# Two graph layers on one core: the products with W1 and W2 taken after the sums over A, first four rows side by side

### Which function is being tuned?

```python
# x: 8192x128, A: 8192x8192, W1, W2: 128x128, b1, b2: 128, all float32
h = relu(A @ (x @ W1) + b1)
h = relu(A @ (h @ W2) + b2)
y = x + h
out = (y - mean(y, -1)) / sqrt(var(y, -1) + 1e-5)
```

### What was edited?

In the first layer x itself is the weight: s = A x is summed, copied from PSUM to SBUF, and then four float32 products of 128x128 per row make s W1 with the features on the free axis, onto a bank that ScalarE has filled with b1. In the second layer the weight is h, and in the closing stage u = A h of a row, completed in SBUF, is multiplied by W2 in the same way onto a bank filled with b2; the result lies as it is stored, so the transposes are gone. VectorE adds x in an operation of its own after the product. The first four rows go column by column, four rows to a column, into four PSUM banks, with the first layer only; x is loaded and split as their columns come. The last row's normalising and its store are divided between two engines.

```diff
-AHEAD = [Ahead(0, "z", 0, 1), ...
+FIRST = 4
-def row_plan(phase, blocks):
+def row_plan(r, blocks):
-    known = GROUP * phase
+    known = r - r % GROUP
+    fresh = range(known - (FIRST if known == FIRST else GROUP), known)
-    again = [(AGAIN, q, kb) for q in range(phase) for kb in range(known - GROUP, known)]
+    again = [(AGAIN, q, kb) for q in range(r % GROUP, known, GROUP) for kb in fresh]
...
+        first_rows = [(LAYER1, r, kb) for kb in range(blocks - GROUP) for r in range(FIRST)]
+        first_rows += [(LAYER1, r, kb) for r in range(FIRST) for kb in range(blocks - GROUP, blocks)]
...
-        one = psum("one", [P, 2, BLOCK])
+        one = psum("one", [P, FIRST, BLOCK])
-        small = psum("small", [P, 2, BLOCK])
+        small = psum("small", [P, BLOCK])
...
 # SyncE
-            x_follows = {1: 1, 3: 2}
-            x_follows.update({2 * kb - 2: kb for kb in range(3, blocks)})
-            load_x(0)
+            sp.dma_start(side[:, 0, :HALF * P], x_n[0, :, :HALF * P]).then_inc(x_half_in, 16)
+            sp.dma_start(a_raw[:, 0, 0, :], a_t[0, :, 0, :]).then_inc(a_half_in, 16)
+            sp.dma_start(a_raw[:, 0, 1, :], a_t[0, :, 1, :]).then_inc(a_in[0], 16)
+            sp.dma_start(side[:, 0, HALF * P:], x_n[0, :, HALF * P:]).then_inc(x_in[0], 16)
+            x_follows = {FIRST * CHUNKS * (kb - 1) + 2: kb for kb in range(1, blocks - 1)}
...
 # ScalarE
+            def seed_b1(r):
...
+                nc.scalar.copy(small[:, :].rearrange("p (t d) -> p t d", d=D),
+                               b1_sb[:, :].unsqueeze(1).broadcast_to([P, TILES, D])).then_inc(b1_seeded, 1)
-            def seed(w):
...
-                nc.scalar.copy(again[:, w % 2, :], side[:, w, :]).then_inc(seeded, 1)
+            def seed_b2(w):
...
+                    nc.scalar.copy(tiles, b2_sb[:, :].unsqueeze(1).broadcast_to(list(tiles.shape)))\
+                        .then_inc(b2_seeded, 1)
...
 # VectorE
+            def take_s(r):
...
+                nc.vector.tensor_copy(s_sb[:, :], one[:, r % FIRST, :]).then_inc(s_made, 1)
-            def add_x(w):
+            def complete(w):
                 dve.wait_ge(a_used, row_ends(w))
...
-                nc.vector.tensor_tensor(side[:, w, :], again[:, w % 2, :], x_again[:, w, :], ALU.max)\
-                    .then_inc(residual_made, 1)
+                    nc.vector.tensor_tensor(side[:, w, k], again[:, w % 2, k], side[:, w, k], ALU.add)\
+                        .then_inc(u_made, 1)
+            def add_x(w, pairs):
+                for pair in pairs:
+                    dve.wait_ge(out_summed, w + 1 + (pair if w == last_row else 0))
...
+                    nc.vector.scalar_tensor_tensor(
+                        out=residual_pair(w, pair).rearrange("p (f b) -> p f b", b=2), in0=by_turns(out_bank(w, pair)),
+                        scalar=0.0, in1=by_turns(x_again[:, w, pair * 2 * D:(pair + 1) * 2 * D]),
+                        op0=ALU.max, op1=ALU.add).then_inc(residual_made, 1)
...
 # TensorE
-            def sum_y(kb):
...
-                    last = nc.tensor.matmul(bank_of_y(kb, t)[:, t * D:(t + 1) * D], side[:, kb, t * P:(t + 1) * P],
-                                            w1_sb[:, :], start=True, stop=True)
-            def sum_z(r):
+            def sum_h(r):
+                pe.wait_ge(b1_seeded, r + 1)
+                pe.wait_ge(s_made, r + 1)
                 for t in range(TILES):
-                    last = nc.tensor.matmul(small[:, 0, t * D:(t + 1) * D], h1[:, t * P:(t + 1) * P],
-                                            w2_sb[:, :], start=True, stop=True)
+                    last = nc.tensor.matmul(small[:, t * D:(t + 1) * D], s_sb[:, t * P:(t + 1) * P], w1_sb[:, :],
+                                            start=False, stop=True, skip_group_check=True)
-            def turn(w):
...
-                    last = nc.tensor.transpose(pairs(w)[:, t // 2, t % 2, :], side[:, w, t * P:(t + 1) * P], id_sb[:, :])
+            def sum_out(w):
...
+                    last = nc.tensor.matmul(out_bank(w, pair)[:, at:at + D], side[:, w, t * P:(t + 1) * P],
+                                            w2_sb[:, :], start=False, stop=True, skip_group_check=True)
...
             for w, i in plan.order:
...
                 if w >= 1 and i == (2 if w == 1 else 1):
-                    turn(w - 1)
-            turn(last_row)
+                    sum_out(w - 1)
+            sum_out(last_row)
```

More of the change, by code:

```diff
@@ L20 @@
 GROUP = 2
+FIRST = 4
 ALIGN = 32
 ALONE = 2
-FILLERS = 5
+FILLERS = 7
 EPS = 1e-5
@@ L34 @@
 Ahead = namedtuple("Ahead", "row where column freed_by")
-AHEAD = [Ahead(0, "z", 0, 1), Ahead(1, "z", 2, 3), Ahead(5, "y", 0, 3), Ahead(9, "y", 4, 7), Ahead(13, "y", 8, 11)]
-KEPT = {(0, 0): ("z", 4), (0, 1): ("z", 6), (1, 0): ("z", 8), (1, 1): ("z", 10)}
+AHEAD = [Ahead(0, "h", 0, 1), Ahead(1, "h", 2, 3), Ahead(5, "x", 0, 3), Ahead(9, "x", 4, 7), Ahead(13, "x", 8, 11)]
+KEPT = {(0, 0): ("h", 4), (0, 1): ("h", 6), (1, 0): ("h", 8), (1, 1): ("h", 10)}
 BEHIND = 14
-def row_plan(phase, blocks):
-    known = GROUP * phase
+def row_plan(r, blocks):
+    known = r - r % GROUP
+    fresh = range(known - (FIRST if known == FIRST else GROUP), known)
     own, ahead = list(range(known, known + GROUP)), list(range(known + GROUP, blocks))
-    single = [(LAYER1, None, kb) for kb in (ahead[:-1] + own + ahead[-1:] if phase else own + ahead)]
-    again = [(AGAIN, q, kb) for q in range(phase) for kb in range(known - GROUP, known)]
-    fused = [(FUSED, None, kb) for kb in range(known)]
+    single = [(LAYER1, r, kb) for kb in ahead[:-1] + own + ahead[-1:]]
+    again = [(AGAIN, q, kb) for q in range(r % GROUP, known, GROUP) for kb in fresh]
+    fused = [(FUSED, r, kb) for kb in range(known)]
     begin = single[:-2][:2]
     light = begin + again + single[len(begin):-2]
-    paired = len(light) - (ALONE if GROUP * (phase + 1) == blocks else 0)
+    paired = len(light) - (ALONE if known + GROUP == blocks else 0)
     plan, used = [], 0
@@ L65, in __init__ @@
         self.blocks = blocks
[L66 to L71, removed]
+        self.chunks = []
+        first_rows = [(LAYER1, r, kb) for kb in range(blocks - GROUP) for r in range(FIRST)]
+        first_rows += [(LAYER1, r, kb) for r in range(FIRST) for kb in range(blocks - GROUP, blocks)]
+        for kind, r, kb in first_rows:
+            for half in range(CHUNKS):
+                self.chunks.append(Chunk(kind, r, kb, half, [("one", r)], None, r == 0 and kb == 0))
+        for r in range(FIRST, blocks):
+            for kind, of, kb in row_plan(r, blocks):
                 sums = {LAYER1: [("one", r)], FUSED: [("one", r), ("two", r)],
-                        AGAIN: [("again", phase, of)]}[kind]
+                        AGAIN: [("again", r - r % GROUP, of)]}[kind]
                 for half in range(CHUNKS):
@@ L77, in __init__ @@
                         home = KEPT[kb - (blocks - GROUP), half]
-                    self.chunks.append(Chunk(kind, of, kb, half, sums, home, r == 0 and kb == 0))
+                    self.chunks.append(Chunk(kind, of, kb, half, sums, home, False))
         self.closing = len(self.chunks)
-        self.row_begins.append(self.closing)
         self.order = []
@@ L116, in __init__ @@
             seen.add(s[-1])
+        self.row_of_last = {self.last["one", r]: r for r in range(blocks)}
+        self.column_begins = {min(n for n, c in enumerate(self.chunks) if c.kb == kb and not c.native)
+                              for kb in range(blocks)}
+        self.x_split_at = {FIRST * CHUNKS * (kb - 1) + 4: kb for kb in range(1, blocks - 1)}
+        self.x_split_at[FIRST * CHUNKS * (blocks - 3) + 6] = blocks - 1
         self.last_of_column = {c.kb: n for n, c in enumerate(self.chunks) if ("one", blocks - 1) in c.sums}
@@ L123, in __init__ @@
                 n += 1
-            assert self.row_begins[-2] < n < self.closing
+            assert self.last["one", blocks - 2] < n < self.closing
             self.ahead_at[n] = a
@@ L144, in __init__, with gnn_kernel @@
             self.made[n] = split
-def gnn_kernel(nc, a_t, x_t, w1, b1, w2, b2, ident, out):
-    blocks = x_t.shape[1] // BLOCK
+def gnn_kernel(nc, a_t, x_n, w1, b1, w2, b2, out):
+    blocks = x_n.shape[0]
     plan = Plan(blocks)
@@ L165, in sem @@
             return ctx.enter_context(nc.semaphore(name))
[L169 to L173, removed]
+        base_of_x = -(-nc.sbuf_base // ALIGN) * ALIGN
+        x_hi = sb("x_hi", [P, blocks, BLOCK], F32R)
+        x_lo = sb("x_lo", [P, blocks, BLOCK], F32R)
+        h_hi = sb("h_hi", [P, blocks, BLOCK], F32R)
+        h_lo = sb("h_lo", [P, blocks, BLOCK], F32R)
         size = blocks * BLOCK * mybir.dt.size(F32)
[L175 to L179, removed]
+        x_hi_place = nc.alloc_sbuf_tensor_at("x_hi_place", [P, blocks, BLOCK], F32, offset=base_of_x)
+        x_again = nc.alloc_sbuf_tensor_at("x_again", [P, blocks, BLOCK], F32, offset=base_of_x + size)
```

(268 more changed lines are left out.)

110 lines of the change are left out of this document (47 added, 63 removed).

### What did one profiled run look like?

The page is one execution under the profiler, slowest core; times in us unless marked ns, Lnnn a source line. Parts: engine busy times, 40 slices in busy tenths (PEclk is TensorE's granted clock), DMA queues, the critical chain, the costliest instruction groups (busy, mean ns, idle before and its releaser), DMA issues.

```text
span 1449.4 us, 16816 instructions
## 1 busy us (share of the span) xinstructions
PE 1439.4 (99%) x6450; PEld 1187.0 (82%) x6450; DVE 1052.4 (73%) x1032; ACT 871.3 (60%) x916; POOL 0.2 (0%) x4
## 2 busy tenths in 40 slices
PE   9999999999999999999999999999999999999998
PEld 7888888888888888888888888888888888888776
DVE  6888877777777777767676667667667567667886
ACT  5777766666655555556555555545545455556785
POOL 0000000000000000000000000000000000000000
PEclk9999999999999999999999999999999999999999
DMA  9999999889888888888888888888887788988994
GB/s 371 355 387 343 344 350 319 306 319 328 300 287 304 292 302 289 284 283 286 280 280 277 267 278 278 262 268 278 259 269 264 254 257 280 327 304 310 339 353 167
DMA packets 122335, 431.23 MB, mean 298 GB/s; under 512 B 13840, under 2 KB 14224, under 8 KB 122256
## 3 DMA queue, kind: packets, MB, share of 16 engines
q1 hardware_dynamic: 122112, 430.10, 86.5%
q10 hardware_dynamic: 144, 0.07, 0.0%
HBM read 425.92 MB, written 4.19 MB: 297 GB/s over the span
## 4 chain that ended last, share of the span: by engine, by line
PE 99%; DVE 0%; DMA 0%; ACT 0%; issue 0%; ACTq 0%
PE one L563 16%; PE one L565 16%; PE one L567 16%; PE again L563 9%; PE again L567 9%; PE again L565 9%; PE two L565 7%; PE two L563 7%; PE two L567 7%; PE again L559 1%; PE small L585 1%; PE small L574 1%; PE one L594 0%; DMA w_sb<-w 0%; PE one L559 0%; DVE a_lo L416 0%
## 5 line engine op out<-in xcount | busy, mean ns | idle before, releaser
L416 DVE TENSOR_TENSOR a_lo<-a_raw,a_hi 128x1024 fp32r<-128x1024 f32 x775 | 941.9, 1223 | 355.1 <-ACT a_hi L326 312.9
L326 ACT CAST a_hi<-a_raw 128x1024 fp32r<-128x1024 f32 x775 | 810.6, 1050 | 524.6 <-PE two L567 371.7
L563 PE MATMUL one<-a_hi,y_lo 128*128 128x512 f32 x1012 | 396.3, 392 | 1.3 <-DVE a_lo L416 1.3
L565 PE MATMUL one<-a_hi,y_hi 128*128 128x512 f32 x1012 | 393.8, 389 | 0.0
L567 PE MATMUL one<-a_lo,y_hi 128*128 128x512 f32 x1012 | 393.8, 389 | 0.0
L563 PEld LDWEIGHTS one<-a_hi,y_lo 128*128 128x128 f32 x1012 | 190.0, 188 | 40.5 <-issue 2.1
L567 PEld LDWEIGHTS one<-a_lo,y_hi 128*128 128x128 f32 x1012 | 189.9, 188 | 39.5
L565 PEld LDWEIGHTS one<-a_hi,y_hi 128*128 128x128 f32 x1012 | 190.1, 188 | 38.4
L563 PE MATMUL again<-a_hi,z_lo 128*128 128x512 f32 x538 | 214.9, 399 | 0.1
L567 PE MATMUL again<-a_lo,z_hi 128*128 128x512 f32 x538 | 209.6, 390 | 0.0
L565 PE MATMUL again<-a_hi,z_hi 128*128 128x512 f32 x538 | 209.4, 389 | 0.0
(11 more groups left out here) (66 smaller groups left out, 307.8 us busy)
## 6 DMA issues: line engine op xcount, KB each, us to landing
a_raw<-a_t SPq DMA_DIRECT2D x787, 512.0 KB, 5.1
side<-x_t SPq DMA_DIRECT2D x16, 256.0 KB, 8.2
x_again<-x_t SPq DMA_DIRECT2D x16, 256.0 KB, 4.3
out<-side SPq DMA_DIRECT2D x16, 256.0 KB, 5.5
z_lo_place<-a_t SPq DMA_DIRECT2D x6, 512.0 KB, 7.1
y_hi_place<-a_t SPq DMA_DIRECT2D x3, 512.0 KB, 6.4
w_sb<-w ACTq DMA_DIRECT2D x1, 64.0 KB, 3.6
w_sb<-w SPq DMA_DIRECT2D x1, 64.0 KB, 4.8
```

Of the source, the lines that this page charges most:

```text
L326: nc.scalar.copy(hi(n), raw(n)).then_inc(a_hi_made, 1)
L416: nc.vector.tensor_tensor(lo(n), raw(n), hi(n), ALU.subtract).then_inc(a_lo_made, 1)
L563: nc.tensor.matmul(total(s), lo_of[:, c.kb, k], hi(n)[:, t, :], start=begins, stop=False, skip_group_check=goes_on)
L565: nc.tensor.matmul(total(s), hi_of[:, c.kb, k], hi(n)[:, t, :], start=False, stop=False, skip_group_check=goes_on)
```

### How fast was the old version?

| quantity | value |
|---|---|
| median time of the runs | 1451.41 us |
| profiled execution, its own time | 1451.21 us |
| its span | 1449.4 us |
| TensorE matmul busy | 1439.4 us (99%) |
| VectorE busy | 1052.4 us (73%) |
| ScalarE busy | 871.3 us (60%) |
| DMA moved | 431.23 MB, mean 298 GB/s |
| chain that ended last | PE 99% |
| granted TensorE clock | 0.999 |

### Did it help?

The edit cost 0.55% of the run time.

| quantity | before | after |
|---|---|---|
| median time of the runs | 1451.35 us (1451.12 to 1451.69) | 1459.2 us (1458.78 to 1460.41) |
| span of the profiled execution | 1449.4 us | 1457.5 us |

The changed kernel is slower by 0.55%: ratio 1.0055, 95% interval 1.0045 to 1.0064. The forecast was 1447 us.

The account below looks back on a forecast made before the run. The prediction took TensorE to bound the kernel. TensorE's 16.6 us less at the start and 7.4 us more in the close made 9 us less; with 3 + 2 us lost, 1451.4 - 9 + 5 = 1447 us, range 1439 to 1456.

Parts of the forecast that it names:

- TensorE bounds the kernel: Whole kernel: TensorE holds 99% of the chain; the change was put at 9 us less for TensorE alone.
- The products x W1 leave the first rows: First rows: thirteen of sixteen blocks of x W1 still to do at the first split chunk, 13 x 0.89 = 11.6 us saved.
- The first split chunk begins at about 8 us: Start: without a product and copy ahead, that chunk begins at about 8 us where it began at 13.06 us.
- Three resources level in the first rows: First four rows, per column: TensorE 10.9 us, DMA 11.0, VectorE 10.5 plus gaps; none can catch up, 3 us lost.
- In the close 7.4 us of products and 2 us from VectorE's added pass: Closing rows: products replacing turns add 16 x 0.46 = 7.4 us; VectorE's second pass, 89 of 98 us busy, loses 2 us.
- The strongest way to the other side: DMA at only 385 GB/s over the first 71 MB adds 10 us; VectorE setting closing rows, another 4: about 1456 us.

### Why was the prediction wrong?

The main cause of the measured outcome is the order of the small operations in the closing stage. The change gave VectorE a pass of its own for x and moved measure and invert on VectorE, and root on ScalarE, one chunk later in each row; the diff lines ahead of the prediction do not show this move, and the prediction does not count it. It closed a ring: normalise on ScalarE stands in front of the rounding of the next chunk, VectorE's invert stands behind the rests of that chunk and the one after it, and the next normalise waits for that invert. The ring took 7.70 us a row, where TensorE needed 6.76 us in most rows and 6.37 us in every fourth. With normalise alone moved to a later place the kernel took 1446.47 us, with measure, root and invert put back to their earlier places 1447.72 us, both with the whole of the change's work, where the changed kernel took 1459.2 us; and the kernel before, given only the later order, went from 1450.86 to 1467.01 us.

Point by point:

- *TensorE bounds the kernel.* True of the rows up to the close. In the closing rows it was no longer on the chain: 90% of the chain in place of 99%.
- *The products x W1 leave the first rows, 11.6 us less.* Right in kind, misread by one block: at the first split chunk two of sixteen were done and not three, so 14 x 0.89 = 12.5 us were there to be saved. All that came before the close ended 10.7 us earlier.
- *The first split chunk begins at about 8 us, 5 us earlier.* Wrong in size: it began at 12.31 us, 0.75 us earlier (at 11.09 and 13.23 us in the two runs that only reorder the close). The estimate took away the product and the copy ahead of it and left out that the chunk must land: ScalarE began on it at 9.86 us, released by DMA, which moved 255 GB/s over the first 10 us.
- *Three resources level in the first rows, 3 us lost.* Right in kind, and near in size. Of 0.75 + 12.5 us, 10.7 arrived, so 2.5 us were lost (2.8 and 1.6 us in those two runs). DMA held 404 to 414 GB/s. The Trainium skill, DMA: Bandwidth & Descriptors, section Bandwidth, says that for loads from HBM to SBUF the HBM side binds at about 358 GB/s for a core, and its table gives 425 GB/s for a load of 16 MB, issued from GpSimd with the pair's other core idle. This trace, one core alone with its loads issued from SyncE, lies nearer the second.
- *In the close 7.4 us of products and 2 us from VectorE's added pass.* This is the step that failed. The stretch from the last small product before the close to the end grew by 18.8 us, not 9.4. The prediction priced the closing rows by busy time, VectorE's 89 of 98 us, and concluded that there was room. It did not go along the order in which ScalarE and VectorE wait for each other. With the ring cut that stretch grew by 6.2 us, so that the products were priced nearly right and the pass on VectorE cost nothing that shows: of 92 us in the closing rows TensorE was busy for all, VectorE for 82.9.
- *The strongest way to the other side: DMA at 385 GB/s and VectorE setting the closing rows, 1456 us.* It named the closing rows, with the wrong mechanism. DMA did not fall, and VectorE was not full: in the ring it was busy for 73.5 of 92 us. Its sum does not come out either: with 10 us in place of 3 and 6 in place of 2 the prediction's terms give 1451.4 - 9 + 16 = 1458 us. That this lies next to the measured 1459.2 us is chance.

The sum of 1447 us came out, but for another kernel: it is the time with the ring cut. That is partly luck. The start gave 4.2 us less than forecast (0.75 in place of 5), and this was made up by 0.9 us from the block that was miscounted, 0.5 us in the first rows (2.5 lost in place of 3) and 3.2 us in the close (6.2 in place of 9.4).

The ring could be foretold from the two programs and the durations before. Along it stand normalise 1.5, the bank's copy 0.6, rounding 1.0, rest 1.2, measure 0.8, rest 1.2, completion 0.7 and invert 0.95 us, 8 us in all; the kernel before with only the later order took 7.52 us a row, as steps overlap a little. With measure ahead of the second chunk's rest and invert ahead of the third's, as the kernel before had it, the way back runs past one rest alone, and by those terms it would take 1.5 + 0.6 + 1.0 + 1.2 + 0.95 = 5.3 us (an estimate), below TensorE's 6.31. That accounts for the earlier order being free.

The ring needs engines that take their instructions strictly in turn, and the trace agrees: in the ring's rows ScalarE waited 1.35 us for shift, the last step of invert, in front of normalise, and the rounding of the second chunk started only when normalise and the bank's copy were done. The Trainium skill, PSUM — Partial Sum Buffer, section Engine vs sequencer instructions, states the same of ScalarE and VectorE: their queues are strict FIFO.

### What carries over to other kernels?

Where two engines feed each other in a loop over rows, add up the round trip in program order (what stands in each queue between a wait and the operation that releases the next one) and hold it against the bottleneck's time for one row; busy shares cannot show it, since in this ring no engine but TensorE was busier than 80%. An operation that waits for the other engine's late result belongs behind the work that the other engine needs; here that move of normalise on ScalarE took the kernel from 1459.2 to 1446.47 us. When a change leaves TensorE's busy time alone and the chain moves off TensorE, look for such a ring before blaming the added work.

### What did the runs show of the hardware?

DMA kept 404 to 414 GB/s for 170 us with loads of 512 KB and 256 KB, so that a stage which asked for 407 GB/s lost only 2.5 us. It was slow to start: 255 GB/s over the first 10 us, although the loads were issued from 0.73 us on. The run with the earlier places, whose start is the same, moved 279 GB/s there, and so did the kernel before; what holds the start back was not tested.
